# The output projection of two pairs as seven products of halves, moved into the second stage

## The diff under test

The projection of one quad is a product of two row blocks (its two pairs, 128 rows each) with two column blocks of `w_o` (512 each) over two halves of the inner dimension (256 each), eight products of blocks before. The new kernel forms them by the Winograd form of Strassen's scheme, with seven products: GpSimd makes four sums of the values' halves for each quad (`sum_values`) and, once, four of the weight blocks (`sum_wo`); TensorE accumulates several products in one PSUM bank while VectorE adds the bank's state to x1 at the right moments (`add_x`). The first stage now stores the values and x plus bias (in the phase order that x1 has) to DRAM; the second stage loads them, projects quad q+2 while it convolves and feeds quad q, and stores x1. The second stage steps by quads; tiles, banks and the turn are placed anew. The diff, cut:

```diff
+A11, A12, S1, S2, S3, S4, A22 = range(7)
+B11, B21, T1, T2, B22, T3, T4 = range(7)
+B12 = T4
...
-            def store_x1(t, r, c):
-                sp.wait_ge(x1_ready, 2 * (t + 1))
-                sp.dma_start(x1_d[t], x1[:, :, :].rearrange("p q j -> p (q j)")).then_inc(x1_stored, 16)
+            def store_vals(t, r, c):
+                sp.wait_ge(vals_out, 2 * (t + 1))
+                sp.dma_start(vals_d[t], vals[:, c, :, :].rearrange("p a n -> p (a n)")).then_inc(vals_stored[c], 16)
+
+            def store_xb(t, r, c):
+                sp.wait_ge(x_biased, t + 1)
+                sp.dma_start(xb_d[t], xb[:, :, :].rearrange("p q j -> p (q j)")).then_inc(xb_stored, 16)
...
+            def load_vals(t, r, c):
+                if live(r - 1):
+                    sp.wait_ge(vals_low, 4 * r)
+                sp.wait_ge(vals_stored[c], 16 * (r + 1))
+                sp.dma_start(vals_in[:, c, :, :].rearrange("p a n -> p (a n)"), vals_d[t]).then_inc(vals_in_done, 16)
+
+            def load_xb(t, r, c):
+                if live(r - 1):
+                    sp.wait_ge(x1_stored[c], 16 * r)
+                sp.dma_start(x1[:, c, :, :].rearrange("p q j -> p (q j)"), xb_d[t]).then_inc(xb_in[c], 16)
+
+            def store_x1(t, r, c):
+                sp.wait_ge(x1_added, 7 * r + (5, 7)[c])
+                sp.dma_start(x1_d[t], x1[:, c, :, :].rearrange("p q j -> p (q j)")).then_inc(x1_stored[c], 16)
...
-            def bias_residual(t, r, c):
+            def bias_x(t, r, c):
                 if isinstance(t, int) and t == 0:
                     pool.wait_ge(bo_in, 16)
-                pool.wait_ge(res_in, 16 * (t + 1))
-                nc.gpsimd.tensor_tensor(x_res[:, :], x_res[:, :], bo[:, :], ALU.add).then_inc(x_biased, 1)
+                pool.wait_ge(x_in[c], 16 * (r + 1))
+                if live(t - 1):
+                    pool.wait_ge(xb_stored, 16 * t)
+                nc.gpsimd.tensor_tensor(xb[:, :, :], x_sb[:, c, :].rearrange("p (j q) -> p q j", q=PH),
+                                        bo[:, :].rearrange("p (j q) -> p q j", q=PH), ALU.add).then_inc(x_biased, 1)
+
+            def sum_wo():
+                pool.wait_ge(wo_copied, PH)
+                nc.gpsimd.tensor_tensor(wo_raw[:, T1], wo_raw[:, B12], wo_raw[:, B11], ALU.subtract).then_inc(wo_summed, 1)
+                nc.gpsimd.tensor_tensor(wo_raw[:, T3], wo_raw[:, B22], wo_raw[:, B12], ALU.subtract).then_inc(wo_summed, 1)
+                pool.wait_ge(wo_summed, 1)
+                nc.gpsimd.tensor_tensor(wo_raw[:, T2], wo_raw[:, B22], wo_raw[:, T1], ALU.subtract).then_inc(wo_summed, 1)
+                pool.wait_ge(wo_summed, 3)
+
+                nc.gpsimd.tensor_tensor(wo_raw[:, T4], wo_raw[:, B21], wo_raw[:, T2], ALU.subtract).then_inc(wo_summed, 1)
...
+            def sum_values(q):
+                pool.wait_ge(vals_in_done, 32 * (q + 1))
+                if live(q - 1):
+                    pool.wait_ge(vals_low, 4 * q)
+                halves = [vals_in[:, 0, 0:2, :], vals_in[:, 0, 2:4, :], vals_in[:, 1, 0:2, :], vals_in[:, 1, 2:4, :]]
+                nc.gpsimd.tensor_tensor(val_sums[:, S1 - S1], halves[2], halves[3], ALU.add).then_inc(vals_summed, 1)
+                pool.wait_ge(vals_summed, 4 * q + 1)
+                nc.gpsimd.tensor_tensor(val_sums[:, S2 - S1], val_sums[:, S1 - S1], halves[0], ALU.subtract).then_inc(vals_summed, 1)
+                nc.gpsimd.tensor_tensor(val_sums[:, S3 - S1], halves[0], halves[2], ALU.subtract).then_inc(vals_summed, 1)
+                pool.wait_ge(vals_summed, 4 * q + 2)
+                nc.gpsimd.tensor_tensor(val_sums[:, S4 - S1], halves[1], val_sums[:, S2 - S1], ALU.subtract).then_inc(vals_summed, 1)
+
+            def wo_low_part(*blocks):
+                for n in blocks:
+                    pool.wait_ge(wo_high, n + 1)
+                    nc.gpsimd.tensor_tensor(wo_lo[:, n], wo_raw[:, n], wo_hi[:, n].bitcast(F32),
+                                            ALU.subtract).then_inc(wo_low, 1)
...
-            def values_high_part(t, r, c):
+            def values_out(t, r, c):
                 act.wait_ge(vals_acc, t + 1)
-                if live(t - 1):
-                    act.wait_ge(out_acc, 2 * t)
+                if live(t - 2):
+                    act.wait_ge(vals_stored[c], 16 * r)
                 for b in range(2):
-                    nc.scalar.activation(vals_hi[:, :, rows_of(b)],
-                                         vo_ps[b][:, 0:HP * SEQ].rearrange("p (a n) -> p a n", a=HP),
-                                         ACT.Copy).then_inc(vals_high, 1)
+                    nc.scalar.activation(vals[:, c, :, rows_of(b)],
+                                         vo_ps[b][:, c * HP * SEQ:(c + 1) * HP * SEQ].rearrange("p (a n) -> p a n", a=HP),
+                                         ACT.Copy).then_inc(vals_out, 1)
...
+            def vals_high_part(q, *parts):
+                for part in parts:
+                    if live(q - 1):
+                        act.wait_ge(out_acc, 7 * (q - 1) + (2, 4, 6, 7)[part])
+                    if part in (1, 2):
+                        act.wait_ge(vals_summed, 4 * q + (2, 4)[part - 1])
+                    else:
+                        act.wait_ge(vals_in_done, 32 * (q + 1))
+                    dst, src = ((vals_hi[:, A11:S1].rearrange("p k a n -> p (k a) n"), vals_in[:, 0]),
+                                (vals_hi[:, S1:S3], val_sums[:, 0:2]),
+                                (vals_hi[:, S3:A22], val_sums[:, 2:4]),
+                                (vals_hi[:, A22], vals_in[:, 1, 2:4, :]))[part]
+                    nc.scalar.activation(dst, src, ACT.Copy).then_inc(vals_high, 1)
...
+            def vals_low_part(q, *parts):
+                for part in parts:
+                    dve.wait_ge(vals_high, 4 * q + part + 1)
+                    dst, src, high = ((vals_lo[:, A11:S1].rearrange("p k a n -> p (k a) n"), vals_in[:, 0],
+                                       vals_hi[:, A11:S1].rearrange("p k a n -> p (k a) n")),
+                                      (vals_lo[:, S1:S3], val_sums[:, 0:2], vals_hi[:, S1:S3]),
+                                      (vals_lo[:, S3:A22], val_sums[:, 2:4], vals_hi[:, S3:A22]),
+                                      (vals_lo[:, A22], vals_in[:, 1, 2:4, :], vals_hi[:, A22]))[part]
+                    nc.vector.tensor_tensor(dst, src, high.bitcast(F32), ALU.subtract).then_inc(vals_low, 1)
+
+            def add_x(q, *ops):
+                for op in ops:
+
+                    c, half, bank, products, sums = ((0, 0, chain_ps, 1, 0), (0, 0, plain_ps, 2, 1), (1, 1, pair_ps, 3, 0),
+                                                     (0, 1, chain_ps, 4, 0), (0, 1, pair_ps, 5, 4), (1, 1, chain_ps, 6, 3),
+                                                     (1, 0, chain_ps, 7, 0))[op]
+                    if op in (0, 2):
+                        dve.wait_ge(xb_in[c], 16 * (q + 1))
+                    if sums:
+                        dve.wait_ge(x1_added, 7 * q + sums)
+                    dve.wait_ge(out_acc, 7 * q + products)
+                    part = x1[:, c, half_of(half), :]
+                    nc.vector.tensor_tensor(part, bank[:, :].rearrange("p (q j) -> p q j", j=NJ), part,
+                                            ALU.add).then_inc(x1_added, 1)
...
-            def project(t, r, c):
-                pe.wait_ge(vals_low, 2 * (t + 1))
-                for b in range(2):
-                    n = 0
-                    for a in range(HP):
-                        for v, w in ((vals_hi, wo_hi), (vals_hi, wo_lo), (vals_lo, wo_hi)):
-                            last = pe.matmul(vo_ps[b][:, :], v[:, a, :], w[:, a, b * BANK:(b + 1) * BANK],
-                                             start=(n == 0), stop=(n == 3 * HP - 1))
-                            n += 1
-                    last.then_inc(out_acc, 1)
+            def product(bank, left, right, fresh):
+                n = 0
+                for a in range(2):
+                    for v, w in ((vals_hi, wo_hi), (vals_hi, wo_lo), (vals_lo, wo_hi)):
+                        last = pe.matmul(bank[:, :], v[:, left, a, :], w[:, right, a, :], start=(fresh and n == 0),
+                                         stop=(n == 5), skip_group_check=True)
+                        n += 1
+                last.then_inc(out_acc, 1)
+
+            def out_first(q):
+
+                if isinstance(q, int) and q == 0:
+                    pe.wait_ge(wo_low, B11 + 1)
+                    pe.wait_ge(bands_low, 2)
+                pe.wait_ge(vals_low, 4 * q + 1)
+                if live(q - 1):
+                    pe.wait_ge(x1_added, 7 * q)
+                product(chain_ps, A11, B11, True)
+                if isinstance(q, int) and q == 0:
+                    pe.wait_ge(wo_low, B21 + 1)
+                product(plain_ps, A12, B21, True)
+                if isinstance(q, int) and q == 0:
+                    pe.wait_ge(wo_low, T1 + 1)
```

(179 more changed lines are left out.)

425 lines of the change are left out of this document (224 added, 201 removed).

## The program it belongs to

```python
# x (128, 64, 1024): 128 sequences of 64 rows
y = einsum('boi,bih->boh', agg_w, x) + agg_b[:, :, None]     # agg_w from a small conditioning network
q, k, v = split(y @ w_qkv.T + b_qkv, 3)                      # 8 heads of 64
scores = where(causal, einsum('bhfc,bhtc->bhft', k, q), -10000.)
vals = einsum('bhft,bhfc->bhtc', softmax(scores, axis=-2), v)
x = x + vals.reshape(b, 64, 512) @ w_o.T + b_o               # w_o (1024, 512): the output projection
c = grouped_conv(x, weight, 9 taps, 4 groups) + ctx[:, :, None] + bias[None, :, None]
out = x + scale * (c @ (2. * kernel - 1.))                   # kernel (1024, 1024) of 0 and 1
```

## The kernel as it stood

| what | before |
| --- | --- |
| time, median of 3 runs (lowest to highest) | 2332.23 us (2331.85 to 2333.81) |
| the profiled execution: its own time, its span | 2333.16 us, 2331.4 us |
| TensorE busy (PE) | 2293.5 us, 98% |
| VectorE busy (DVE) | 1206.1 us, 52% |
| GpSimd busy (POOL) | 723.6 us, 31% |
| ScalarE busy (ACT) | 325.8 us, 14% |
| mean granted TensorE clock, share of full speed | 0.993 |
| DMA, mean rate | 98 GB/s |

### Its profile

One profiled execution on the slowest core, in us unless ns is written; L12 is line 12 of the kernel. 1 busy time (PEld: TensorE's weight loads), 2 busy tenths in 40 slices (PEclk: granted clock), 3 DMA queues, 4 the chain that ended last, 5 costly groups with the idle time before them and its releaser, 6 DMA issues.

```text
span 2331.4 us, 52274 instructions
## 1 busy us (share of the span) xinstructions
PE 2293.5 (98%) x21158; PEld 2044.5 (88%) x21158; DVE 1206.1 (52%) x1982; ACT 325.8 (14%) x556; POOL 723.6 (31%) x469
## 2 busy tenths in 40 slices
PE   6999999999999999999999999999899999999999
PEld 5998899998889998889998889998688888888887
DVE  4355545545555555554545554556554445544444
ACT  3110100110100110100110100011122222222221
POOL 1122222222222232222232222233354544454443
PEclk8999999999999999999999999999899999999999
DMA  6211221211212211212211212212365555555554
GB/s 212 80 59 59 88 69 67 69 60 59 87 67 70 68 61 59 88 63 74 68 61 59 85 62 77 68 59 72 87 177 163 158 163 162 162 157 161 165 164 130
DMA packets 156135, 228.46 MB, mean 98 GB/s; under 512 B 27621, under 2 KB 110565, under 8 KB 155877
## 3 DMA queue, kind: packets, MB, share of 16 engines
q1 hardware_dynamic: 155948, 225.50, 30.9%
HBM read 155.96 MB, written 69.47 MB: 97 GB/s over the span
## 4 chain that ended last, share of the span: by engine, by line
PE 97%; DMA 1%; SPq 1%; DVE 1%; issue 0%; POOL 0%; ACT 0%; ACTq 0%
PE qkv_ps L1110 32%; PE qkv_ps L1253 20%; PE qkv_ps L1120 16%; PE vo_ps L1161 15%; PE y_ps L1236 8%; PE y_ps L1089 3%; PE vo_ps L1150 2%; PE score_ps L1137 2%; DMA rows_z<-in_L_attn_w_qkv_dram 0%; DMA win<-x_d 0%; PE y_ps L1056 0%; SPq L392 0%; DMA mix_d<-mix 0%; DMA exp_d<-exp_split 0%; PE vo_ps L1068 0%
## 5 line engine op out<-in xcount | busy, mean ns | idle before, releaser
L1110 PE MATMUL qkv_ps<-y_hi,wqk_hi 128*128 128x256 f32 x2048 | 582.4, 284 | 0.4 <-POOL y_lo L526 0.4
L1110 PE MATMUL qkv_ps<-y_lo,wqk_hi 128*128 128x256 f32 x2048 | 575.6, 281 | 0.0
L1110 PE MATMUL qkv_ps<-y_hi,wqk_lo 128*128 128x256 f32 x2048 | 575.1, 281 | 0.0
L526 POOL TENSOR_TENSOR y_lo<-y_sum,y_hi 128x512 fp32r<-128x512 f32 x128 | 162.9, 1294 | 800.1 <-ACT y_hi L645 800.1
L1253 PE MATMUL qkv_ps<-signs,conv_hi 128*128 128x512 f32 x1024 | 401.1, 392 | 6.8 <-POOL conv_lo L567 6.8
L1253 PE MATMUL qkv_ps<-signs,conv_lo 128*128 128x512 f32 x1024 | 400.4, 391 | 0.0
L1110 PEld LDWEIGHTS qkv_ps<-y_hi,wqk_hi 128*128 128x128 f32 x2048 | 385.8, 188 | 7.1 <-POOL y_lo L526 0.8
L1110 PEld LDWEIGHTS qkv_ps<-y_lo,wqk_hi 128*128 128x128 f32 x2048 | 386.0, 188 | 1.2
L1110 PEld LDWEIGHTS qkv_ps<-y_hi,wqk_lo 128*128 128x128 f32 x2048 | 386.1, 189 | 0.0
L974 DVE SCALAR_TENSOR_TENSOR result<-qkv_ps,scale_sb,x_res 128x512 f32<-128x512 f32 x128 | 147.3, 1152 | 247.5 <-PE qkv_ps L1253 247.5
L1253 PEld LDWEIGHTS qkv_ps<-signs,conv_hi 128*128 128x128 f32 x1024 | 193.3, 189 | 46.0 <-issue 7.0
(11 more groups left out here) (135 smaller groups left out, 3029.4 us busy)
## 6 DMA issues: line engine op xcount, KB each, us to landing
x_res<-in_x_dram SPq DMA_DIRECT2D x64, 512.0 KB, 4.5
x_d<-x SPq DMA_DIRECT2D x64, 512.0 KB, 2.9
win<-x_d SPq DMA_DIRECT2D x512, 64.0 KB, 2.8
x_res<-x_d SPq DMA_DIRECT2D x64, 512.0 KB, 4.3
out_dram<-result SPq DMA_DIRECT2D x64, 512.0 KB, 3.0
x_sb<-in_x_dram SPq DMA_DIRECT2D x63, 512.0 KB, 4.3
aggb_sb<-aggb_d SPq DMA_DIRECT2D x64, 64.0 KB, 4.0
convb_sb<-convb_d SPq DMA_DIRECT2D x64, 64.0 KB, 3.7
```

Of the source, the lines that this page charges most:

```text
L526: nc.gpsimd.tensor_tensor(y_lo[:, slot, :, cols], y_sum[:, :, rows_of(b)], y_hi[:, slot, :, cols].bitcast(F32), ALU.subtract).then_inc(y_l ...
L1110: last = pe.matmul(qkv_ps[i % 2][:, half * 2 * P:(half + 1) * 2 * P], w[:, h, cols], y[:, slot, h, :], start=(n == 0), stop=(n == 3 * HC - 1))
```

## On the chip

New time over old: 0.9959, so close to no change.

| what | after | before |
| --- | --- | --- |
| time, median of 6 runs (lowest to highest) | 2321.72 us (2320.8 to 2325.29) | 2331.49 us (2330.55 to 2333.81) |
| ratio to the kernel before, 95% interval | 0.9959 (0.9949 to 0.9969) | |
| the profiled execution: time, span | 2321.84 us, 2320.0 us | 2333.16 us, 2331.4 us |
| TensorE (PE) busy; idle, as span less busy | 2255.0 us; 65.0 us | 2293.5 us; 37.9 us |
| mean granted TensorE clock | 0.991 | 0.993 |

The kernel is faster by 0.41%, about 10 us, where 39 us were forecast. TensorE lost 38.5 us of busy time, close to the price of the products saved, and got 27.1 us of new idle time.

The account below looks back on a forecast made before the run. The prediction took TensorE to bound the kernel where the change acts. From 2332 us it took off 43 us for saved matmuls and added 4 us, giving 2293 us, between 2281 and 2318 us.

Parts of the forecast that it names:

- The price of the products: Output projection on TensorE: 0.225 us per matmul, 42 instead of 48 for two pairs, 192 fewer in all, saving 43 us.
- The second stage: Second-stage step of two pairs grows from about 20 to 29 us; VectorE, busy about 20 of these, and GpSimd keep up.
- The first stage: First-stage step of two pairs falls from 50.05 to 39.3 us; VectorE's softmax still fits, with about a microsecond to spare.
- The rival named: GpSimd's strided bias add takes twice 2.40 us; 31 first-stage steps gain about 2 us each; 2361 us with worse turn; slower 0.12.
- The turn: Between the stages: some 15 to 20 us of waits, about what is lost now; the sum adds 4 us.

## Afterwards

### Why the prediction was wrong

**The main cause.** Seven products instead of eight did save their price: with the six saved matmuls put back into each quad, the second-stage step is 1.36 us longer and the kernel 39.7 us slower. But new waits of TensorE took most of that back. Its busy time fell by 38.5 us and its idle time rose by 27.1 us, which leaves 11.4 us of span. Of the new idle time 20.9 us are in the first stage and 6.1 us in the turn between the stages. What was lost in the first stage comes from the order of work in three queues (the fetch of TensorE's instructions behind a store, GpSimd's program, the DMA queue): with three changes of order and no other the kernel takes 2300.13 us, 32.3 us below the kernel before instead of 9.8. (Here and below a kernel is compared with the kernel before as measured beside it, so differences of medians from different sittings come out a little otherwise.) The 7 us that are still missing to the forecast of 2293 us are, by an estimate from that run's trace, 3.8 us of waiting in the last first-stage step and the rest in the turn, with 16.8 us idle against 10.8 before.

**The price of the products: right.** The prediction took 0.225 us for a matmul and 192 matmuls fewer, 43 us. Six cost 1.36 us, 0.227 us each.

**The second stage: right.** It was to grow to about 29 us a step with VectorE keeping up. It takes 29.87 us with TensorE busy in 400 of 400 us. VectorE's adds were mis-sized on the safe side, 1.13 us where 0.69 us was measured, with the new layout's operands without a stride; VectorE is busy for 17.4 us of a step, where about 20 were reckoned.

**The first stage: this step failed.** The prediction had its step fall from 50.05 to 39.3 us, with VectorE's softmax fitting by a microsecond, and put all other waits there at nothing. They came to 24 us. The step itself is 38.84 us, and VectorE's softmax does not limit it: with the three orders changed TensorE waits for no engine in the first stage's loop. What was not looked at is what the moved work stands in front of:

- The branch back at the loop's end fetches 16 KB of instructions. The second pair's values are now stored just before it, and the fetch starts 2.2 to 2.8 us into the branch instead of 1.0 in ten of 13 rounds. The array then runs out of work, 4.1 us after the branch starts, before it ends: 10.4 us of waits in all. With that store issued later, nothing else changed, the kernel took 2314.19 us, 8.5 us less than with the change, and 2.0 us of these waits were left. Why three of the 13 fetches start early all the same stays open.
- Four sums of weight blocks, 9.6 us in a row on GpSimd, stand ahead of a mask: one wait of 6.2 us. With the sums made in an idle gap of the same step this wait is gone (2313.49 us, 9.2 us less by the medians, 4.8 us by the spans).
- The first loads of projection weights stand in the DMA queue behind two stores of x plus bias: one wait of 5.2 us. Small loads behind the last such stores hold up the last step by 2.9 us. With the weight loads ahead of these stores, beside the two other moves, the 5.2 us are gone; the last step's wait stays.

**The rival named was half right.** The prediction's way to a slower kernel was that GpSimd's bias add takes twice its time on strided rows, so that the next mask waits for it and every first-stage step gains 2 us. The add does slow down, from 2.40 to 3.88 us, 1.6 times. It does not cost every step 2 us: in the steady step GpSimd has time for it. It lengthens the waits of whatever queues behind it: with the add on contiguous rows, which leaves x plus bias in the wrong order, the kernel took 2309.41 us, the waits for the weight rows and behind the sums fell by 3.7 and 3.0 us, and the last step's 2.9 us went.

The Trainium skill, GPSIMD Engine Reference, section Performance pitfalls for Q7 kernels, puts reads with a byte step over 8, in kernels written for that engine's cores, at about half as much again per element. This step is 32 bytes, and the trace agrees in kind: 62% more.

**The turn: right in kind, too small.** It was to have 15 to 20 us of waits and to be about 4 us worse than before. TensorE is idle there for 16.9 us against 10.8 before, in stretches of 100 us, and its clock is at half speed, 1.2 GHz, for 20.5 us against 17.1. So the waits lie in the forecast's range, but 6.1 us above those before, and the clock comes on top, where the sum allowed 4 us for both. From the trace alone, and not tried: the waits are on VectorE, which has the last quad's softmax and the new adds in one queue, and whose operations stretch there while GpSimd splits the weight blocks (one of VectorE's low parts of 128x512 takes 2.88 us; the mean of its kind over the kernel is 1.04 us).

**The clock.** It falls to half around the longer waits: TensorE stands from 159.7 to 165.9 us, and from 162.7 to 169.6 us the granted clock is 0.5, 1.2 GHz. Right after that wait matmuls of 128x256 start 0.21 us apart, and 0.12 us apart ahead of it, so such a wait costs more than its length. From 60 us on such stretches last 30.7 us after the change against 17.1 before.

### What to carry to other kernels

When work moves from one stage to another, price not only the engine that it leaves, but each queue that it enters: what stands right behind the moved store, load or sum, and how long can that wait? Here single waits of 5 and 6 us and a microsecond in most loop rounds added up to over half of a forecast gain of 39 us, and reordering alone got that back. Look at the loop's back edge too: see what is in flight at the moment at which the busiest engine jumps, and try the large transfers elsewhere.

### What the runs showed of the hardware

- A loop's back edge on TensorE is not free. In the first stage's loop, two quads long, each branch holds one 16,384-byte transfer on the instruction queue and takes 3.3 to 3.7 us with no data in flight, up to 5.1 us behind a 256 KB store. In the second stage's shorter loop it takes 0.21 us with no wait of the array. Here the array had work for 4.1 us from the branch's start: a branch of 3.74 us cost nothing, one of 3.91 us 0.05 us, one of 4.66 us 0.81 us. The waits view named VectorE's `v_sb` for it, not the branch.
- Not every fetch behind that store is late: in 13 branches the second, sixth and tenth started theirs after 1.05 to 1.36 us, the others after 2.2 to 2.8 us, with 0.31 to 0.33 MB in flight beside all of them. No run shows why.
- The Trainium skill, Runtime: NRT & Kernel Launch, section Instruction fetch mechanics, says that a taken branch to a page outside the fetch window waits for a DMA of that page. The trace agrees: one fetch in each of the 13 long branches. That this fetch can wait behind the kernel's own stores is what issuing the store later showed: the fetch then started mostly 1.7 us into the branch, not 2.2 to 2.8.
- GpSimd's add of 128x1024 float32 takes 2.40 us on contiguous rows and 3.88 us when both inputs step by 32 bytes. VectorE's add from PSUM of 128x512 takes 1.13 us with a strided operand and 0.69 us without.
